# Input weights of a routed expert layer's last steps in three passes instead of one fp32 matmul each

## The edit

The input weights of steps 2 to 4 are split into halves too, and their products become three fp32r passes; `xT` is split once. The halves get two rings of their own, one for w1 and one for w2, with two blocks of room each. ScalarE makes all high halves. The low halves of w1 are subtracted on GpSimd and those of w2 on VectorE. VectorE's order moves: the splits of w3 stand apart from `low_hidden`, and steps 1 to 3 add their biases behind the next w2 halves, while the last step adds its biases ahead of `low_hidden`.

```diff
+class SplitRing:
+    def __init__(self, nc, ctx, name, slots):
+        self.slots = slots
+        self.w_hi = ctx.enter_context(nc.sbuf_tensor(f"{name}_hi", [P, slots, BLOCK], F32R))
+        self.w_lo = ctx.enter_context(nc.sbuf_tensor(f"{name}_lo", [P, slots, BLOCK], F32R))
+        self.hi_done = nc.alloc_semaphore(name=f"{name}_hi_done")
+        self.lo_done = nc.alloc_semaphore(name=f"{name}_lo_done")
+        self.blocks = []
...
     def raw_free(self, n):
-        return (self.lo_done, self.split_at[n] + 1) if n in self.split_at else self.used_by[n]
+        if n in self.split_at:
+            ring, m = self.split_at[n]
+            return ring.lo_done, m + 1
+        return self.used_by[n]
...
+        if m >= ring.slots:
+            act.wait_ge(*self.used_by[ring.blocks[m - ring.slots]])
+        self.nc.scalar.copy(ring.w_hi[:, m % ring.slots, 0:w], self.raw[:, n % RAW_SLOTS, 0:w]).then_inc(ring.hi_done, 1)
+
+    def low(self, engine, n):
+
+        (ring, m), w = self.split_at[n], self.widths[n]
+        engine.wait_ge(ring.hi_done, m + 1)
+        engine.tensor_tensor(ring.w_lo[:, m % ring.slots, 0:w], self.raw[:, n % RAW_SLOTS, 0:w],
+                             ring.w_hi[:, m % ring.slots, 0:w].bitcast(F32), ALU.subtract).then_inc(ring.lo_done, 1)
...
+        self.rings = [SplitRing(core.nc, ctx, f"{name}_w{i + 1}", 2) for i in range(2)]
...
+                self.w12[s] = [block(BLOCK, (self.h_done, 2 * s + 1 + (i // 2 if s else 1)), (self.rings[i // 2] if s >= 2 else None))
+                               for i in range(2 if s == 0 else 4)]
...
+    def next_in(self, s, half):
+
+        return self.w12[s + 2][2 * half:2 * half + 2] if s + 2 < self.STEPS else []
...
             else:
-                core.project(pe, bank[:, s % 2, :], self.w12[s][0:2], DM).then_inc(self.h_done, 1)
-                core.project(pe, bank[:, 2 + s % 2, :], self.w12[s][2:4], DM).then_inc(self.h_done, 1)
+                wait(pe, self.x_lo_done, 1)
+                for half in range(2):
+                    for k in range(KC):
+                        n = self.w12[s][2 * half + k // 2]
+                        if k % 2 == 0:
+                            stream.ready(pe, n)
+                        mm = three_pass(pe, bank[:, 2 * half + s % 2, :], self.xT_hi[:, k, :], self.xT_lo[:, k, :],
+                                        *stream.halves(n, k % 2 * DM, (k % 2 + 1) * DM), k == 0, k == KC - 1)
+                    mm.then_inc(self.h_done, 1)
...
+        act.wait_ge(norm.x_back_done, norm.i + 1)
+        nc.scalar.copy(self.xT_hi[:], self.core.xT[:]).then_inc(self.x_hi_done, 1)
         for s in range(self.STEPS):
             n = self.columns(s)[1]
             act.wait_ge(self.a1_done, s + 1)
             nc.scalar.activation(self.a1[:, s % 2, 0:n], self.a1[:, s % 2, 0:n], ACT.Silu).then_inc(self.silu_done, 1)
-            for block in self.w3[s]:
+            for block in self.w3[s] + self.next_in(s, 0):
                 stream.high(act, block)
             act.wait_ge(self.h_turned, s + 1)
             wait(act, self.y_done, s - 1)
...
             if s == 1:
                 act.wait_ge(self.gate_turned, 1)
                 nc.scalar.copy(self.gateT[:], bank[0:E1, 6, P:2 * P]).then_inc(self.gateT_read, 1)
+            for block in self.next_in(s, 1):
+                stream.high(act, block)
...
         biased(0)
         product(0)
+        dve.wait_ge(self.x_hi_done, 1)
+        nc.vector.tensor_tensor(self.xT_lo[:], self.core.xT[:], self.xT_hi[:].bitcast(F32), ALU.subtract).then_inc(self.x_lo_done, 1)
         ranks(self.masked[:], E1, self.rank[:])
...
-        low_hidden(0)
+        low_outputs(0)
         for s in range(1, self.STEPS):
-            biased(s)
+            if s == self.STEPS - 1:
+                biased(s)
+            low_hidden(s - 1)
+            for block in self.next_in(s - 1, 1):
+                self.core.stream.low(dve, block)
+            if s < self.STEPS - 1:
+                biased(s)
             product(s)
-            low_hidden(s)
+            low_outputs(s)
+        low_hidden(self.STEPS - 1)
...
+        for s in range(self.STEPS):
+            for block in self.next_in(s, 0):
+                core.stream.low(pool, block)
```

More of the change, by code:

```diff
@@ L63, in __init__, with block @@
         self.raw = ctx.enter_context(nc.sbuf_tensor("w_raw", [P, RAW_SLOTS, BLOCK], F32))
-        self.w_hi = ctx.enter_context(nc.sbuf_tensor("w_hi", [P, SPLIT_SLOTS, BLOCK], F32R))
-        self.w_lo = ctx.enter_context(nc.sbuf_tensor("w_lo", [P, SPLIT_SLOTS, BLOCK], F32R))
+        self.common = SplitRing(nc, ctx, "w", SPLIT_SLOTS)
         self.loaded = [nc.alloc_semaphore(name=f"raw_loaded{i}") for i in range(RAW_SLOTS)]
-        self.hi_done = nc.alloc_semaphore(name="w_hi_done")
-        self.lo_done = nc.alloc_semaphore(name="w_lo_done")
-        self.widths, self.used_by, self.offset, self.split_at, self.split = [], [], [0], {}, []
+        self.widths, self.used_by, self.offset, self.split_at = [], [], [0], {}
         self.n_load = 0
-    def block(self, width, used_by, split=False):
+    def block(self, width, used_by, ring=None):
         n = len(self.widths)
@@ L76, in block @@
         self.offset.append(self.offset[-1] + P * width)
-        if split:
-            self.split_at[n] = len(self.split)
-            self.split.append(n)
+        if ring is not None:
+            self.split_at[n] = (ring, len(ring.blocks))
+            ring.blocks.append(n)
         return n
     def raw_free(self, n):
-        return (self.lo_done, self.split_at[n] + 1) if n in self.split_at else self.used_by[n]
+        if n in self.split_at:
+            ring, m = self.split_at[n]
+            return ring.lo_done, m + 1
+        return self.used_by[n]
     def load(self, sp, until):
@@ L96, in high @@
     def high(self, act, n):
-        m, w = self.split_at[n], self.widths[n]
+        (ring, m), w = self.split_at[n], self.widths[n]
         self.arrived(act, n)
[L99 to L107, removed]
+        if m >= ring.slots:
+            act.wait_ge(*self.used_by[ring.blocks[m - ring.slots]])
+        self.nc.scalar.copy(ring.w_hi[:, m % ring.slots, 0:w], self.raw[:, n % RAW_SLOTS, 0:w]).then_inc(ring.hi_done, 1)
+    def low(self, engine, n):
+        (ring, m), w = self.split_at[n], self.widths[n]
+        engine.wait_ge(ring.hi_done, m + 1)
+        engine.tensor_tensor(ring.w_lo[:, m % ring.slots, 0:w], self.raw[:, n % RAW_SLOTS, 0:w],
+                             ring.w_hi[:, m % ring.slots, 0:w].bitcast(F32), ALU.subtract).then_inc(ring.lo_done, 1)
     def ready(self, pe, n):
         if n in self.split_at:
-            pe.wait_ge(self.lo_done, self.split_at[n] + 1)
+            ring, m = self.split_at[n]
+            pe.wait_ge(ring.lo_done, m + 1)
         else:
@@ L115, in halves @@
     def halves(self, n, start, stop):
-        s = self.split_at[n] % SPLIT_SLOTS
-        return self.w_hi[:, s, start:stop], self.w_lo[:, s, start:stop]
+        ring, m = self.split_at[n]
+        return ring.w_hi[:, m % ring.slots, start:stop], ring.w_lo[:, m % ring.slots, start:stop]
     def columns(self, n, start, stop):
@@ L300, in __init__ @@
             if g % 2 == 1:
-                self.wk[g // 2] = block(BLOCK, (self.absorbed, KC * (g + 1)), split=True)
+                self.wk[g // 2] = block(BLOCK, (self.absorbed, KC * (g + 1)), ring=core.stream.common)
             self.wq[g] = [first, block(BLOCK, (self.q_done, g + 1))]
@@ L308, in __init__ @@
             if g > 0:
-                self.wo[g - 1] = [block(BLOCK, (self.out_done, 2 * g - 1 + h), split=True) for h in range(2)]
-        self.wo[GROUPS - 1] = [block(BLOCK, (self.out_done, 2 * GROUPS - 1 + h), split=True) for h in range(2)]
+                self.wo[g - 1] = [block(BLOCK, (self.out_done, 2 * g - 1 + h), ring=core.stream.common) for h in range(2)]
+        self.wo[GROUPS - 1] = [block(BLOCK, (self.out_done, 2 * GROUPS - 1 + h), ring=core.stream.common) for h in range(2)]
         self.last = (self.out_done, 2 * GROUPS)
@@ L1012, in __init__ @@
             if g >= 2:
-                self.wo[g - 2] = [block(BLOCK, (self.out_done, 2 * (g - 2) + h + 1), split=True) for h in range(2)]
+                self.wo[g - 2] = [block(BLOCK, (self.out_done, 2 * (g - 2) + h + 1), ring=core.stream.common) for h in range(2)]
         self.last = (self.out_done, 2 * GROUPS)
@@ L1234, in __init__ @@
         self.a1, self.a2, self.hid = [sb(n, [P, 2, DM]) for n in ("a1", "a2", "hid")]
+        self.xT_hi, self.xT_lo = [sb(n, [P, KC, P], F32R) for n in ("xT_hi", "xT_lo")]
         self.hT_hi, self.hT_lo = [sb(n, [P, 2, DM], F32R) for n in ("hT_hi", "hT_lo")]
         names = ("x_biased", "r_done", "step", "exp_done", "gate_turned", "gateT_read", "h_done", "a1_done", "a2_done",
-                 "silu_done", "hid_done", "h_turned", "hT_hi_done", "hT_lo_done", "y_done")
```

(30 more changed lines are left out.)

## What the kernel has to compute

```python
logits = xt @ router_w + router_b
...
gate = jnp.zeros((T, E), x.dtype).at[jnp.arange(T)[:, None], idx].add(vals)

def step(y, p):
    w1, b1, w2, b2, w3, b3, ge = p
    h = jax.nn.silu(xt @ w1 + b1) * (xt @ w2 + b2)
    return (y + ge[:, None] * (h @ w3 + b3), None)
y, _ = jax.lax.scan(step, jnp.zeros_like(xt), (ew1, eb1, ew2, eb2, ew3, eb3, gate.T))
z = jax.nn.silu(xt @ sw1 + sb1) * (xt @ sw2 + sb2) @ sw3 + sb3
return (y + z).reshape(shape)
```

## Baseline

| | |
|---|---|
| Time, median of 3 runs | 382.62 us |
| The profiled execution, time | 383.23 us |
| Its span on the slowest core (core 3) | 381.2 us |
| Spans of the 8 cores | 376.7 to 381.2 us |
| Busy share, TensorE matmul / VectorE / ScalarE / GpSimd | 94% / 53% / 37% / 11% |
| First matmul of hidden(2) / hidden(3) / hidden(4) begins | 335.95 / 347.63 / 357.85 us |
| Last output pass ends | 375.43 us |

### One profiled run, no edit

The page is one execution under the profiler, slowest core; times in us unless marked ns, Lnnn a source line. Parts: engine busy times, 40 slices in busy tenths (PEclk is TensorE's granted clock), DMA queues, the critical chain, the costliest instruction groups (busy, mean ns, idle before and its releaser), DMA issues. The chain is left out here.

```text
span 381.2 us, 6567 instructions; the slowest of 8 cores (376.7 to 381.2 us)
## 1 busy us (share of the span) xinstructions
PE 359.7 (94%) x2720; PEld 278.9 (73%) x2720; DVE 201.6 (53%) x375; ACT 141.1 (37%) x242; POOL 41.3 (11%) x43
## 2 busy tenths in 40 slices
PE   8899999689999999999999989999998999999983
PEld 7799987475566589877659888888877896544562
DVE  0333444659553543593442866766665452735673
ACT  1233232346434340645121334444434534313450
POOL 0000000200000011142101222222220140100000
PEclk9999999969999999999999989999999999999998
DMA  7999998024435777800366978899898701697700
GB/s 189 306 342 294 306 306 303 18 86 138 165 126 157 268 254 165 307 6 2 112 218 200 296 218 263 269 232 290 237 295 202 256 9 46 208 260 258 269 6 28
DMA packets 23532, 75.39 MB, mean 198 GB/s; under 512 B 4416, under 2 KB 4928, under 8 KB 23248
## 3 DMA queue, kind: packets, MB, share of 16 engines
q1 hardware_dynamic: 23360, 74.72, 63.6%
q10 hardware_dynamic: 144, 0.26, 0.3%
HBM read 74.71 MB, written 0.26 MB: 197 GB/s over the span
## 5 line engine op out<-in xcount | busy, mean ns | idle before, releaser
L106 DVE TENSOR_TENSOR w_lo<-w_raw,w_hi 128x1024 fp32r<-128x1024 f32 x45 | 55.5, 1264 | 17.7 <-ACT w_hi L101 17.6
L101 ACT CAST w_hi<-w_raw 128x1024 fp32r<-128x1024 f32 x45 | 45.5, 1044 | 12.9 <-DMA w_raw<-in_weights_dram 12.6
L155 PE MATMUL banks<-w_raw,xT 128*128 128x512 f32 (+2 forms) x96 | 38.8, 553 | 0.1
L1036 PE MATMUL banks<-xT,w_raw 128*128 128x128 f32 x256 | 32.3, 286 | 1.4 <-DVE l1a_by_sin L1169 1.3
L162 PEld LDWEIGHTS banks<-still 128*128 128x128 f32 x234 | 29.5, 204 | 4.2 <-issue 3.0
L1036 PEld LDWEIGHTS banks<-xT,w_raw 128*128 128x128 f32 x256 | 30.8, 200 | 2.0 <-DVE l1a_by_sin L1169 1.4
L343 PE MATMUL banks<-xT,w_raw 128*128 128x128 f32 x256 | 30.6, 276 | 1.8 <-DMA w_raw<-in_weights_dram 1.2
L343 PEld LDWEIGHTS banks<-xT,w_raw 128*128 128x128 f32 x256 | 29.8, 192 | 3.1 <-DMA w_raw<-in_weights_dram 1.8
L162 PE MATMUL banks<-still 128*128 128x128 f32 x234 | 30.9, 290 | 1.1 <-DVE still L539 1.1
L155 PEld LDWEIGHTS banks<-w_raw,xT 128*128 128x128 f32 x96 | 17.3, 190 | 18.6 <-issue 17.5
L412 PE MATMUL banks<-l0a_u,w_raw 128*128 128x512 f32 x64 | 28.7, 593 | 0.2 <-DVE l0a_u L581 0.2
(11 more groups left out here) (205 smaller groups left out, 652.7 us busy)
## 6 DMA issues: line engine op xcount, KB each, us to landing
w_raw<-in_weights_dram SPq DMA_DIRECT2D x128, 512.0 KB, 7.1
f_b<-in_f_b_dram SPq DMA_DIRECT2D x2, 1152.0 KB, 12.7
l0a_xkT<-in_xkT_dram SPq DMA_DIRECT2D x4, 512.0 KB, 16.0
w_raw<-in_weights_dram SPq DMA_DIRECT2D x3, 256.0 KB, 11.5
x_bo<-in_x_bo_dram SPq DMA_DIRECT2D x2, 256.0 KB, 8.0
xT<-in_xqT_dram ACTq DMA_DIRECT2D x1, 256.0 KB, 6.7
x<-in_x_rows_dram SPq DMA_DIRECT2D x1, 256.0 KB, 17.0
ctx_raw<-in_ctxT_dram SPq DMA_DIRECT2D x1, 256.0 KB, 15.6
```

The lines of the kernel that those rows point to most:

```text
L101: self.nc.scalar.copy(self.w_hi[:, m % SPLIT_SLOTS, 0:w], self.raw[:, n % RAW_SLOTS, 0:w]).then_inc(self.hi_done, 1)
L106: dve.tensor_tensor(self.w_lo[:, m % SPLIT_SLOTS, 0:w], self.raw[:, n % RAW_SLOTS, 0:w], self.w_hi[:, m % SPLIT_SLOTS, 0:w].bitcast(F32), ...
L155: mm = pe.matmul(out, x[:, k, :], self.stream.columns(blocks[k // per_block], col, col + n), start=start and k == 0, stop=stop and k == KC ...
L1036: mm = pe.matmul(to[:, h * P:(h + 1) * P], stream.columns(self.wq[g][k // 2], col, col + HD), core.xT[:, k, :], start=k == 0 and h == 0, s ...
```

## A guess before measuring

The prediction took TensorE to work almost without a gap in the last stage: minus 4.3 us of matmul plus about 5.1 us of new waits gave 383.4 us, range 380.5 to 386.5 us.

## On the chip

The edit cost 0.99% of the run time.

The changed kernel took 385.86 and 386.80 us in two runs, against 382.42 to 382.62 us before: ratio 1.0099, 95% interval 1.0070 to 1.0129. It is slower by about 3.8 us, which makes 386.3 us by the ratio, inside the forecast range near its upper end. (Runs in which the cores of one die had a lower granted clock are left out; on the chip of the last experiment all runs of both kernels were such, so there only cores 0 to 3, the undisturbed die, are read.)

A forecast was written before the change was run, and what follows sets the result against it.

The forecast's parts named there:

- the gate's copy: Step 3: two new ScalarE casts stand ahead of it, so gate matmul and hidden(3) start some 2.3 us later.
- TensorE saves 1.4 us a step: Last stage, hidden(2) to hidden(4): 24 passes take 5.6 us instead of about 7.0 us, 4.3 us saved in all.
- The forecast waits: New waits in steps 2, 3, 4 and the tail, put at about 5.1 us together, against the matmul saving.
- A GpSimd block takes 2.1 us and a VectorE subtraction 1.26 us: Prices for each step's two GpSimd and two VectorE subtractions; GpSimd's estimated from 1.04 us for half the columns.
- Step 2 keeps its time: w2 casts and step 1 biases come late; turn_hidden(1) stays at 342.7 us, so that step's 1.4 us gain is lost.
- In step 4 GpSimd's second block comes 0.8 us late: Step 4: the block arrives about 0.8 us after TensorE wants it, so the step gains little.
- The tail: End of the last stage: last biases wait behind the subtractions of w3(3), so it ends about 0.8 us later.
- The way to a slower end: Steps 3 and 4 each wait about 4 us more, 391 us; slower by over 2% had chance 0.03.

The follow-up runs named there:

- the last experiment: Against the kernel with all low halves on VectorE, VectorE instead of ScalarE copies the turned gate, behind step 1's product; no comparable time, stage 39.7 us on cores 0 to 3.

## Afterwards

### Why the prediction was right, and where its sum was wrong

The forecast was 383.4 us, no change or a little slower, in a range of 380.5 to 386.5 us. It came out at 385.86 and 386.80 us (ratio 1.0099, so 386.3 us), slower and within 2%, so the direction held and the size was short by about 3 us. The stage below is the stretch from the first turn of the hidden (TensorE's transposing of a step's hidden values) to the last output pass.

That the time stayed inside the range is in part luck: the term that turned out the largest, GpSimd and VectorE holding each other up, was in no sum, and the largest loss that was, 2.3 us for the gate's copy, hardly came.

**The main cause of the measured outcome** is that GpSimd's six subtractions and VectorE's instructions with two operands in SBUF do not run side by side. With the low halves of w1 moved back to VectorE, and nothing else changed, the ratio fell from 1.0099 (1.0070 to 1.0129) to 1.0047 (1.0033 to 1.0062) and the stage on core 1 from 42.0 to 37.7 us. With GpSimd's subtractions made but their result left unused, and no wait on them in TensorE, it stayed at 42.2 us (ratio 1.0121, on the same chip as the 1.0047). By the ratios that is about 2.0 of the 3.8 us. On core 1 the whole loss of the stage goes with it (38.8 us before the change); on five cores a wait for the gate and a fallen clock take its place, as told below.

Point by point:

- *TensorE saves 1.4 us a step, 4.3 us in all.* Right as a price: with all low halves on VectorE, the stretch with the last of these steps took 8.70 us on core 0, where TensorE hardly waited in it, in place of 10.11 us. In the changed kernel the saving turned into waits: 7.0 us in the stage on the profiled core against 1.8 us before. (The forecast waits, 1.4, 2.3, 0.8 and 0.8 us, come to 5.3 us and not to about 5.1; that changes little.)
- *A GpSimd block takes 2.1 us and a VectorE subtraction 1.26 us.* This is the term that was mis-sized. The prices came from the kernel before, where GpSimd has no work in this stage. Beside each other, a GpSimd block took 2.68 us on average (2.39 to 3.34) and one of VectorE's subtractions of w2 1.99 us (up to 3.41, and 1.22 with GpSimd idle), and two small instructions of the gate went from 0.6 to 4.25 us, which no term held. VectorE was held up by 4.6 us in its six subtractions of w2 and 3.65 us in the gate, 8.3 us in all, more than the 7.3 us (6 times 1.22 us) that GpSimd took off it.
- *Step 2 keeps its time.* It grew by 0.9 us. The gate's stretched instructions made the split of w3's first block start at 337.26 in place of 333.19 us, and w2's halves behind it.
- *In step 3 the gate's copy, behind two new casts, costs 2.3 us.* In the changed kernel this hardly showed (a wait of 0.7 against 0.8 us), since TensorE reached the gate later and w3's second block was cast at 343.66, not 344.85 us. Step 3 lost its time on GpSimd's and VectorE's halves. The forecast wait is real behind the other: with all low halves on VectorE it is 1.3 to 2.8 us on five of the eight cores, those on which the casts of w3 ahead of it had waited 0.9 to 2.4 us for their DMA, as forecast. On the slowest core it is 2.2 us, and the granted clock then falls to 0.50 for about 4 us. That is part of why taking GpSimd out does not make the kernel faster than before.
- *In step 4 GpSimd's second block comes 0.8 us late.* On the profiled core TensorE waited 1.16 and 1.57 us for GpSimd's two blocks.
- *The tail, with the last step's biases behind the subtractions of w3 of step 3, ends 0.8 us later.* With GpSimd's low halves out, the stretch from the turn of step 3 to that of step 4 is 5.1 us on core 1 against 4.4 us before: TensorE waits up to 1.7 us for the last product. In the changed kernel it is 4.4 us: there TensorE comes to it later itself, so the 0.7 us does not show.
- *The way to a slower end was GpSimd at 4.2 us a block beside VectorE, 391 us.* This came near the cause and saw half of it: a block took 2.7 and not 4.2 us, and what VectorE lost in turn was not in it.

What remains open: on the three cores with a full clock, the stage of the kernel with all low halves on VectorE is 0.1 to 1.1 us shorter than the 38.8 us of before, of the 4.3 us. Most of the rest on core 1 lies in waits for VectorE's series of work (2.6 us for the hidden). With the gate copied on VectorE besides, VectorE itself waited 1.7 us for the turned gate, and the stage took 39.7 us; an order that keeps both the gate and the halves early was not tried.

### What to carry to other kernels

Before you hand work to GpSimd to relieve VectorE, look at what VectorE runs in that stretch: where its instructions read two operands from SBUF, count what is left of GpSimd's block as time that VectorE loses (here 8.3 us for six blocks of 16.0 us together). Instructions that read PSUM or one operand kept their time here, so the place beside them is worth a trial; no run made it. A price read from rows in which an engine was alone was too low here once a neighbour worked beside it. A wait that a trace does not show can stand right behind the one that it shows, so take the first away before you count on the gain.

### What the runs showed of the hardware that was not expected

- A VectorE instruction of 16 columns took 1.79 us in place of 0.17 us, to the end of a GpSimd subtraction; one with an operand in PSUM took its usual 0.69 us beside it. The Trainium skill's "SBUF — State Buffer", section "SBUF: two separate sides", says that the loser fully blocks, and these rows agree.
- A single wait of TensorE of 2.2 us was followed by a granted clock of 0.50 for about 4 us, on core 0 of the kernel with all low halves on VectorE. There five of eight cores fell to 0.50 after waits of 1.3 to 2.8 us, and none after 0.2 to 0.4 us; but with no low halves of w1 at all, one core waited 2.3 us and stayed at 1.00, so the wait alone does not settle it.
